# Ternary feed-forward of a decoder: where the raw matrices land, where their magnitudes are summed, and in which order the ternary pieces are made

### What is the reference?

```python
HIDDEN = int(2 * D_MODEL * 4 / 3)          # 1365, padded to 1408 = 11 * 128

def ternary_quant(w):
    s = jnp.mean(jnp.abs(w))
    q = jnp.clip(jnp.round(w / s), -1.0, 1.0) * s
    return w + jax.lax.stop_gradient(q - w)
...
x = _layernorm(x + _L0_xattn_ref(x, ctx_1024, ...), axis=-1)     # end of the opening stage
x = _layernorm(x + _L0_ffn_ref(x, L0_ffn_w1, L0_ffn_w3, L0_ffn_w2), axis=-1)
# _L0_ffn_ref: (silu(x @ q(w1).T) * (x @ q(w3).T)) @ q(w2).T, with q = ternary_quant
x = _layernorm(x + _L0_attn... (layer 1: latent attention, axial attention, quantised feed-forward)
```

### Which lines change?

The second and third raw matrices get places inside the opening stage's tiles: w3 over its context and x tiles, w2 over the key, value and query parts of its two weight tiles. They are loaded by the opening stage, after the last use of those tiles by its projections. ScalarE sums all magnitudes in the opening stage: one chunk of w1 in each of steps 112 to 122, four and two chunks of w3 in steps 129 and 130, and the other 16 chunks behind its last step. The ternary stage begins with one reduction, one small matmul and three scalings for all three matrices together. VectorE then makes the pieces of w1 and w3 for blocks 0 and 1, and within round 0, behind each block f, those for block f + 2 and the row block f of w2. The weights of the next stage are loaded once all pieces are made. In three later stages and in this one, TensorE transposes x from its own tile, and GpSimd's copy of it goes away.

```diff
+class Ternary:
+    CHUNK, FT = 512, 11
...
+    def load_rest(self, sp):
+        sp.dma_start(self.raw3[:, :, :], self.of[1]).then_inc(self.full[1], 16)
+        sp.dma_start(self.raw2a[:, :, :], self.of[2][:, 0:6, :]).then_inc(self.full[2], 16)
+        sp.dma_start(self.raw2b[:, :, :], self.of[2][:, 6:self.FT, :]).then_inc(self.full[2], 16)
...
+    def sum_chunk(self, act, n, c):
+        at = n * self.chunks + c
+        if c == 0:
+            act.wait_ge(self.full[n], 32 if n == 2 else 16)
+        if at >= 2:
+            act.wait_ge(self.absed, at - 1)
+        act.activation(self.junk[:, at % 2, :], self.chunk(n, c), ACT.Abs,
+                       accum_out=self.part[:, n, c:c + 1]).then_inc(self.absed, 1)
 opening stage, sync
+            sp.wait_ge(c_lo, UNITS)
+            sp.wait_ge(a_full, a_at["v", UNITS - 1, 0] + 1)
+            sp.wait_ge(q_full, HEADS // 2)
+            tern.load_rest(sp)
 opening stage, scalar
+        sums_at = {HEADS - 16 + c: [(0, c)] for c in range(tern.chunks)}
+        sums_at[HEADS + 1], sums_at[HEADS + 2] = [(1, c) for c in range(4)], [(1, c) for c in (4, 5)]
+        sums_behind = [(1, c) for c in range(6, tern.chunks)] + [(2, c) for c in range(tern.chunks)]
...
+                for n, c in sums_at.get(i, ()):
+                    tern.sum_chunk(act, n, c)
+            for n, c in sums_behind:
+                tern.sum_chunk(act, n, c)
 ternary stage, sync
-            for n, (to, of, _) in list(enumerate(flat))[1:]:
-                if n == 2:
-                    sp.wait_ge(tern, 1)
-                sp.dma_start(to[:, :].rearrange("p (k n) -> p k n", k=of.shape[1]), of).then_inc(raw_full[n], 16)
+            sp.wait_ge(up_in, FT)
+            sp.wait_ge(down_in, FT)
             for weight in ahead:
                 weight.load(sp)
 ternary stage, tensor
-            for n in range(3):
-                pe.wait_ge(mag_ready, n + 1)
-                pe.matmul(m_ps[:, n:n + 1], core.ones[:, :], mag[:, n:n + 1], start=True, stop=True).then_inc(mag_full, 1)
-                pe.wait_ge(scaled, n + 1)
+            pe.wait_ge(mag_ready, 1)
+            pe.matmul(m_ps[:, 0:3], core.ones[:, :], mag[:, :], start=True, stop=True).then_inc(mag_full, 1)
 up(f), down(f)
+                    if b == 0:
+                        pe.wait_ge(up_in, f + 1)
...
+                    if b == 0:
+                        pe.wait_ge(down_in, f + 1)
 ternary stage, scalar: the loop over three matrices with their sums goes away
 ternary stage, vector
-            for n, (of, _, to) in enumerate(flat):
...
-                dve.tensor_scalar(flat_to, of[:, :], half[:, 1, n:n + 1], None, ALU.is_lt).then_inc(prep, 1)
-                dve.wait_ge(prep, n + 1)
-                dve.scalar_tensor_tensor(out=flat_to, in0=of[:, :], scalar=half[:, 0, n:n + 1],
-                                         in1=flat_to.bitcast(F32), op0=ALU.is_gt, op1=ALU.subtract).then_inc(tern, 1)
-            dve.wait_ge(tern, 3)
+            dve.wait_ge(tern.absed, 3 * tern.chunks)
+            dve.tensor_reduce(mag[:, :], tern.part[:, :, 0:tern.chunks], AX_X, ALU.add).then_inc(mag_ready, 1)
...
+            def ups(f):
+                cols = slice(f * P, (f + 1) * P)
+                if f >= 2:
+                    dve.wait_ge(up_in, f - 1)
+                dve.tensor_scalar(t1[:, :, cols], tern.raw1[:, :, cols], half[:, 1, 0:1], None, ALU.is_lt)
+                dve.tensor_scalar(below[:, f % 2, :, :], tern.raw3[:, :, cols], half[:, 1, 1:2], None,
+                                  ALU.is_lt).then_inc(below_up, 1)
+                dve.wait_ge(below_up, f + 1)
+                dve.scalar_tensor_tensor(out=t1[:, :, cols], in0=tern.raw1[:, :, cols], scalar=half[:, 0, 0:1],
+                                         in1=t1[:, :, cols].bitcast(F32), op0=ALU.is_gt, op1=ALU.subtract)
+                dve.scalar_tensor_tensor(out=t3[:, :, cols], in0=tern.raw3[:, :, cols], scalar=half[:, 0, 1:2],
+                                         in1=below[:, f % 2, :, :], op0=ALU.is_gt, op1=ALU.subtract).then_inc(up_in, 1)
+
+            def downs(f):
+                dve.tensor_scalar(t2[:, f, :], tern.row(f), half[:, 1, 2:3], None, ALU.is_lt).then_inc(below_down, 1)
+                dve.wait_ge(below_down, f + 1)
+                dve.scalar_tensor_tensor(out=t2[:, f, :], in0=tern.row(f), scalar=half[:, 0, 2:3],
+                                         in1=t2[:, f, :].bitcast(F32), op0=ALU.is_gt, op1=ALU.subtract).then_inc(down_in, 1)
...
+                    if b == 0:
+                        if f + 2 < FT:
+                            ups(f + 2)
+                        downs(f)
...
+            ups(0)
             x_low(0)
+            ups(1)
             round_of(0, True)
 every stage but the first and the last
-                pool.tensor_copy(xs[:, :, :], core.x[:, bass.ds(b * QT, QT), :]).then_inc(xs_full, 1)
...
-                    mm = pe.transpose(t[:, k * P:(k + 1) * P], xs[:, q, k * P:(k + 1) * P], core.ident[:, :])
+                    mm = pe.transpose(t[:, k * P:(k + 1) * P], core.x[:, b * QT + q, k * P:(k + 1) * P], core.ident[:, :])
```

More of the change, by code:

```diff
@@ L181, in wait, with __init__, place, load_first @@
         eng.wait_ge(self.full, 16)
+class Ternary:
+    CHUNK, FT = 512, 11
+    def __init__(self, nc, ctx, w1, w3, w2, first_home):
+        self.nc, self.of = nc, (w1, w3, w2)
+        n = DK * self.FT * P
+        self.chunks = n // self.CHUNK
+        self.raw1 = first_home[:, 0:n].rearrange("p (k n) -> p k n", k=DK)
+        self.junk = ctx.enter_context(nc.sbuf_tensor("tern_junk", [P, 2, self.CHUNK], BF16))
+        self.part = ctx.enter_context(nc.sbuf_tensor("tern_part", [P, 3, 16], F32))
+        self.full = [ctx.enter_context(nc.semaphore(f"tern_full{n}")) for n in range(3)]
+        self.absed = ctx.enter_context(nc.semaphore("tern_absed"))
+    def place(self, at3, at2a, at2b):
+        self.at3 = at3
+        self.raw3 = self.nc.alloc_sbuf_tensor_at("tern_raw3", [P, DK, self.FT * P], F32, offset=at3)
+        self.raw2a = self.nc.alloc_sbuf_tensor_at("tern_raw2a", [P, 6, D], F32, offset=at2a)
+        self.raw2b = self.nc.alloc_sbuf_tensor_at("tern_raw2b", [P, self.FT - 6, D], F32, offset=at2b)
+    def load_first(self, sp):
+        sp.dma_start(self.raw1, self.of[0]).then_inc(self.full[0], 16)
+    def load_rest(self, sp):
+        sp.dma_start(self.raw3[:, :, :], self.of[1]).then_inc(self.full[1], 16)
+        sp.dma_start(self.raw2a[:, :, :], self.of[2][:, 0:6, :]).then_inc(self.full[2], 16)
+        sp.dma_start(self.raw2b[:, :, :], self.of[2][:, 6:self.FT, :]).then_inc(self.full[2], 16)
+    def row(self, f):
+        return self.raw2a[:, f, :] if f < 6 else self.raw2b[:, f - 6, :]
+    def chunk(self, n, c):
+        if n == 2:
+            return self.row(c)
+        flat = (self.raw1 if n == 0 else self.raw3[:, :, :]).rearrange("p k n -> p (k n)")
+        return flat[:, c * self.CHUNK:(c + 1) * self.CHUNK]
+    def sum_chunk(self, act, n, c):
[6 more added lines that the diff above has]
+                       accum_out=self.part[:, n, c:c + 1]).then_inc(self.absed, 1)
 class Room:
@@ L221, in opening_stage @@
         some = m.sb("some", [P, B])
+        at_wh = nc.sbuf_base
         wh = m.sb("wh", [P, PARTS * 512], F32R)
+        at_wl = nc.sbuf_base
         wl = m.sb("wl", [P, PARTS * 512], F32R)
+        at_c = nc.sbuf_base
         c_in = m.sb("c_in", [P, CK, S])
@@ L227, in opening_stage @@
         xT = m.sb("xT", [P, 2, 2, DK, S], F32R)
+        assert at_c <= home3 and home3 + 4 * DK * tern.FT * P <= nc.sbuf_base
+        tern.place(home3, at_wh, at_wl)
         kT = m.sb("kT", [P, 2, 2, 2, S], F32R)
@@ L818, in _, with ternary_ffn_stage @@
                     dve.tensor_tensor(part(wl, c), part(landing, c), part(wh, c).bitcast(F32), ALU.subtract).then_inc(w_lo, 1)
-def ternary_ffn_stage(core, w1, w3, w2, count, raw, w1_full, ahead, ahead_behind):
+def ternary_ffn_stage(core, tern, count, ahead):
     nc = core.nc
-    FT = w1.shape[2] // P
-    N = FT * DK
+    FT = tern.FT
     RING = 3
@@ L832, in ternary_ffn_stage @@
         m = Room(nc, ctx, "s2")
+        assert nc.sbuf_base == tern.at3
+        t3 = m.sb("t3", [P, DK, FT * P], F32R)
         t1 = m.sb("t1", [P, DK, FT * P], F32R)
-        t3 = m.sb("t3", [P, DK, FT * P], F32R)
         t2 = m.sb("t2", [P, FT, D], F32R)
-        MC = 4 * P
-        junk = m.sb("junk", [P, MC], BF16)
-        part = m.sb("part", [P, 3, N * P // MC])
+        below = m.sb("below", [P, 2, DK, P])
         mag = m.sb("mag", [P, 3])
@@ L854, in ternary_ffn_stage @@
         m_ps = m.ps("m", [P, 512])
[L855 to L858, removed]
+        mag_full, mag_ready, scaled = m.sem("mag_full"), m.sem("mag_ready"), m.sem("scaled")
+        below_up, below_down, up_in, down_in = m.sem("below_up"), m.sem("below_down"), m.sem("up_in"), m.sem("down_in")
         a_full, a_hi, a_out = m.sem("a_full"), m.sem("a_hi"), m.sem("a_out")
@@ L943, in _ @@
         def _(act):
```

(36 more changed lines are left out.)

50 lines of the change are left out of this document (6 added, 44 removed).

### Where does the old version spend its time?

How to read it: one execution, slowest core, us unless ns; L and a number is a source line. 1 busy time by engine, 2 the same in 40 slices (tenths; PEclk the granted TensorE clock), 3 DMA queues, 4 the chain that set the end, 5 groups by cost and what they waited for, 6 DMA issues and landing times. The chain is left out here.

```text
span 2839.0 us, 42702 instructions
## 1 busy us (share of the span) xinstructions
PE 2462.5 (87%) x15730; PEld 1914.1 (67%) x15746; DVE 1754.2 (62%) x4999; ACT 1234.1 (43%) x2998; POOL 318.5 (11%) x801
## 2 busy tenths in 40 slices
PE   5889999999992999899999999997698888886597
PEld 4768999999882999566776676666455555554254
DVE  6656767667876565544455445545466666665797
ACT  3334545445433111243454444343354444444675
POOL 3211000100000000000000000000111211210244
PEclk8999999999995999999999999999899999999799
DMA  4100211212004100000000000000000000000200
GB/s 160 64 23 34 79 35 34 75 35 75 31 8 155 70 1 1 2 1 1 1 1 1 1 1 1 1 1 25 32 5 5 5 5 5 1 5 34 108 27 30
DMA packets 41453, 83.42 MB, mean 29 GB/s; under 512 B 4768, under 2 KB 18080, under 8 KB 40096
## 3 DMA queue, kind: packets, MB, share of 16 engines
q1 hardware_dynamic: 41248, 80.70, 7.9%
HBM read 72.30 MB, written 8.39 MB: 28 GB/s over the span
## 5 line engine op out<-in xcount | busy, mean ns | idle before, releaser
L1990 DVE TENSOR_REDUCE s_nmax<-s_a_ps 128x2 f32<-128x512 f32 x256 | 174.2, 686 | 196.6 <-PE s_a_ps L1772 193.7
L651 ACT ACTIVATE s_p<-s_ms,s_nmax 128x256 f32<-128x256 f32 x256 | 128.5, 503 | 192.1 <-DVE s_nmax L754 192.1
L754 DVE CUSTOM_DVE_ANT_0 s_ms<-s_s_ps,s_bias 128x256 f32<-128x256 f32 x256 | 98.1, 421 | 175.6 <-PE s_s_ps L529 175.2
L1375 ACT ACTIVATE l_wo_w<-l_wo_w,s_nmax 128x128 f32<-128x128 f32 (+1 forms) x256 | 114.4, 447 | 197.8 <-DVE s_nmax L1471 197.0
L1215 PE MATMUL s_s_ps<-l_wqb_w,s_lT 128*128 128x512 f32 x384 | 175.7, 597 | 15.9 <-DVE l_wo_w L1441 15.3
L512 PE MATMUL s_q_ps<-s_xT,s_wh 128*128 128x256 f32 x1024 | 189.3, 285 | 0.0
L914 PE MATMUL s_h_ps<-s_xh,s_t 128*128 128x256 f32 x704 | 173.0, 284 | 9.3 <-DVE s_xl L1002 9.3
L1886 ACT ACTIVATE s_pT<-s_s_ps 128x512 f32<-128x512 f32 x256 | 151.4, 606 | 60.1 <-PE s_s_ps L1785 58.2
L562 PE MATMUL s_y_ps<-s_wh,s_oT 128*128 128x512 f32 x512 | 173.0, 399 | 0.0
L914 PE MATMUL s_h_ps<-s_xl,s_t 128*128 128x256 f32 x704 | 172.4, 283 | 0.0
L512 PEld LDWEIGHTS s_q_ps<-s_xT,s_wh 128*128 128x128 f32 x1024 | 165.2, 193 | 6.0 <-issue 0.5
(11 more groups left out here) (302 smaller groups left out, 6659.6 us busy)
## 6 DMA issues: line engine op xcount, KB each, us to landing
s_x_raw<-kept SPq DMA_DIRECT2D x24, 512.0 KB, 3.2
s_c_in<-in_ctx_T SPq DMA_DIRECT2D x32, 256.0 KB, 2.5
l_wqb_w<-in_l_xwq SPq DMA_DIRECT2D x4, 1024.0 KB, 7.7
l_wqb_w<-in_l_xwo SPq DMA_DIRECT2D x4, 1024.0 KB, 10.3
kept<-s_x_raw SPq DMA_DIRECT2D x8, 512.0 KB, 2.7
l_wo_w<-in_l_wo SPq DMA_DIRECT2D x1, 4096.0 KB, 15.7
s_raw<-in_l_w1T SPq DMA_DIRECT2D x2, 2048.0 KB, 9.9
s_raw<-in_l_w2T SPq DMA_DIRECT2D x2, 2048.0 KB, 21.4
```

What stands on the lines that cost most here:

```text
L651: act.activation(p[:, h % PR, q, :], ms[:, h % 2, q, :], ACT.Exp, scale=-1.0, bias=nmax[:, h % PR, q:q + 1], accum_out=den[:, h % PR, q:q ...
L754: dve.tensor_tensor_reduce(ms[:, h % 2, q, :], s_ps[:, h % 2, q * S:(q + 1) * S], bias[:, h // PER % B, :], -SCALE, 3.0e38, ALU.add, ALU.m ...
L1375: act.activation(p[:, h % PR, q, 0:(q + 1) * P], ms[:, h % 2, q, 0:(q + 1) * P], ACT.Exp, scale=-1.0, bias=nmax[:, h % PR, q:q + 1], accum ...
L1990: dve.tensor_reduce(nmax[:, g % 2, :, 2 * pair + e], a_ps[:, n % 2, :].rearrange("p (q k) -> p q k", q=QT), AX_X, ALU.max, negate=True).th ...
```

### What were the times without the change?

| what | before |
| --- | --- |
| median of 3 runs | 2846.3 us (2844.41 to 2847.32) |
| the profiled execution's own time | 2840.75 us |
| its span | 2839.0 us |
| TensorE matmul busy | 2462.5 us, 87% |
| VectorE busy | 1754.2 us, 62% |
| ScalarE busy | 1234.1 us, 43% |
| GpSimd busy | 318.5 us, 11% |

### Faster or slower?

Run time went down by 0.87%.

The changed kernel takes 2821.8 us (median of 4 runs, 2818.26 to 2823.52), the kernel before 2846.5 us: a ratio of 0.9913, with a 95% interval of 0.9896 to 0.9930. That is 24.7 us less. Timed again on another occasion it took 2823.5 us against 2847.7, a ratio of 0.9921 (0.9906 to 0.9937).

The account below looks back on a forecast made before the run. TensorE was taken to bound the kernel on both sides of the boundary, where a serial chain of 51 us stands; 45 us earlier minus 15 given back in VectorE-bound round 0 makes 30 us less: 2817 us, between 2809 and 2828.

Parts of the forecast that it names:

- The chain at the boundary: Between VectorE's end in the opening stage and the first up-matmul: 51 us of serial work, first up-matmul 45 us earlier.
- ScalarE's sums: End of opening stage: 16 chunks left behind ScalarE's last work, 0.75 us each, end near 865, about with VectorE.
- The sum: Whole kernel: 45 us gained at the boundary minus 15 us given back in round 0, 30 us less, 2817 us.
- give-back: Round 0 of the ternary stage: (4.5 - 2.83) x 9 blocks, 15 us of the gain lost again.
- Round 0: First round of the ternary stage: VectorE bounds it, 4.5 us a block where TensorE needs only 2.83.
- Later rounds: Ternary stage after round 0: they stay as they are.
- The dropped copies of x: Start of a later stage: give back about the microsecond or so that the w1 chunks may cost.
- the sums inside the opening stage: Opening stage: eleven chunks of w1 may hold TensorE up by a microsecond or so.
- the two milder risks named: Ternary stage, milder misses: passes over 128-column pieces lose speed, or the clock stays low in round 0; no size given.
- Pieces of 128 columns: VectorE's passes in the ternary stage: they may lose speed, a milder miss with no size given.
- The granted clock: Round 0: it may stay low as the round no longer fills TensorE, a milder miss with no size given.

### Why was the prediction right?

The prediction was 2817 us (2809 to 2828), and the kernel took 2821.8 us: 24.7 us less than before, where 30 were forecast. The main cause of the gain is that TensorE starts on the ternary feed-forward 46 us sooner, for two reasons that need each other. The raw matrices have landed and their magnitudes are summed before the opening stage ends, and only the first block's pieces stand ahead of the first up-matmul, since VectorE makes the others inside round 0. 20 us of it are given back there.

- The chain at the boundary was said to be serial and removable, 45 us of it. From VectorE's last work in the opening stage to the first up-matmul it was 51.5 us before and 5.6 us after: 45.9 us. With all pieces made ahead of round 0 it was 41.1 us and the kernel took 2839.7 us. With w3 and w2 loaded only after that work, it was 29.3 us and the kernel took 2846.2 us, nothing gained.
- ScalarE's sums were said to end with VectorE's last work, at 0.75 us a chunk. They took 0.61 us a chunk and ended 1.5 us before it. The change no longer waits for each sum before it starts the next, which is the likely reason for the difference; no run changes that alone. With all 33 sums behind ScalarE's last step, 8.7 us more stood ahead of the first up-matmul, and the kernel took 2827.7 us.
- The sum was loose in two places, and this hid a part of the error. The start of the first up-matmul was put at 870.5 us, while its own terms give 865 + 1.5 + 2.1 + 1.3 = 869.9. And passes of 0.35 and 0.65 us make 2.0 us for an up block and 1.0 for a down block, not 2.1 and 1.1, so 4.3 us a block with VectorE's own 1.27, and a give-back of 13 us instead of 15. That the higher figures lie nearer to the measured 2.25 and 1.18 us was luck.
- Round 0 was said to be bound by VectorE, at 4.5 us a block against TensorE's 2.83. It was, at 4.61 us a block with no idle time. With ScalarE making the first passes VectorE needed 3.17 us a block and round 0 took 37.0 us instead of 51.9.
- The size of the give-back was the term that was off: 15 us forecast, 51.9 - 32.3 = 19.6 measured. The difference has four parts. A block took 4.61 instead of 4.5 us (9 x 0.11 = 1.0 us). The first three blocks before the change weren't 2.83 us apart but 1.9, since no down-matmuls are due yet (the first starts at 922.9 us), and the first nine took 943.45 - 919.78 = 23.7 us instead of 25.5 (1.8 us). The last two blocks, left out of the sum, took 4.7 us instead of 4.3 (0.4 us). And a new wait of ScalarE moved the load of its activation table behind the first up-matmuls (1.3 us; with that wait alone taken out round 0 took 50.6 us). These make 15 + 1.0 + 1.8 + 0.4 + 1.3 = 19.5 us.
- Later rounds were said to stay as they are, and did: 254.7 us for the other seven before and 254.5 after.
- The dropped copies of x were said to give back a microsecond, and the sums inside the opening stage to cost one. Neither could be seen, and in the sum they cancelled. Without the copies alone the kernel before took 2847.2 us against 2847.1. The sums inside the opening stage didn't move its end by more than it moves between two executions (864 to 872 us).
- Of the two milder risks named, neither cost anything that shows. Pieces of 128 columns kept most of their speed: a comparison of 512 columns took 0.40 to 0.52 us from start to start and a second pass 0.67, where 0.35 and 0.65 were estimated from whole-matrix passes. The granted clock stood at 0.50 when the first up-matmul began and rose to 1.00 about 5 us later. It did fall back for a while: TensorE waited 2.99 us for pieces up to 880.3 us, and the clock read 0.50 from 880 to 886 us. From 886 to 930 us it was 1.00, although TensorE was busy for only 33.2 of these 44 us. VectorE's blocks stayed 4.61 us apart all along, so the slow stretch was hidden behind VectorE.

In the ternary stage itself the trace shows 45.9 - 19.4 = 26.5 us saved. The median shows 24.7; the other stages vary between executions by more than that difference.

The order of use is worth its price. With all pieces made before round 0, the first up-matmul came 41.1 us behind the opening stage's last VectorE work, the eight rounds took 288.2 instead of 306.4 us, and the kernel took 2839.7 us, some 17 us more than with pieces inside the round. But neither part of the change stands alone: early landing without the order of use saved 7.3 us, the order of use without early landing 0.9 us (not to be told from nothing), and both together 24.7.

### What carries over to other kernels?

When preparation moves from in front of a pipelined loop into its first round, price the whole first round: the engine that prepares, times all blocks and the tail ones too, against the engine that bounds the loop; and then look for an engine that idles in that round. Here ScalarE had room, and giving it the first of the two passes for a piece brought the kernel to 2804 to 2806 us, some 17 to 19 us below the changed one. The idle GpSimd was no such room: it needed some 4.5 us a block by itself where TensorE needs 2.83, and it slowed VectorE's passes over SBUF.

### What did the runs show of the hardware?

- GpSimd and VectorE slow each other down in SBUF. A VectorE comparison of 128x512 values took 482 ns with GpSimd idle and 618 or 1285 ns beside it, by its place in the order; a pass with a second SBUF input took 751 ns and 1044, or 745 and 827; one with an input from PSUM 479 and 475 ns. A GpSimd comparison of 128x512 values took 1.57 us with VectorE idle and up to 2.44 us beside it.
- An additional wait placed in front of ScalarE's first gate moved the 1.28 us load of its activation table from right behind the last copy to behind the end of the wait for the matmuls, 5.4 us later, although the scales that the added wait is for were written by 867.4 us, before that copy began.
- Two executions of the same program differ by up to 3.5 us at the end of the opening stage (865.4 and 868.9 us; 872.4 and 869.3 us), more than several of the terms that are argued about here. Lengths between two events of one trace repeated to 0.6 us (306.4 and 306.7 us; 292.5 and 291.9 us).
